# Last phase of a conv-attention-FFN kernel: fp32 squares for the variance, the last addition joined with the lower clip, one block of the second product in fp32

## The edit

Four things change in the last phase. The variance is summed by TensorE from the fp32 squares, in 4 products in place of 8 in bf16; the second square on ScalarE and the subtraction on GpSimd that made the bf16 halves are gone, and the products stand first in TensorE's slot, the variance's copy earlier in VectorE's. The last addition moves from GpSimd to VectorE, in one operation with the lower clip. Of the three blocks of h only two are split into fp16 halves; the third is clipped in fp32 by GpSimd (h_cut) and multiplied in fp32 with a copy of the weights, as the last product into out_ps. The fp32 weights need one more copy in the setup.

```diff
@@ -169,6 +169,7 @@
         BR = 3
         w1 = sb(top, "w1", [CM + BR, HID], F16)
         w2 = sb(top, "w2", [128, HB, C], F16)
+        w2_last = sb(top, "w2_last", [128, C])
         b2 = sb(top, "b2", [C, 1])
 
         with early:
@@ -423,6 +424,7 @@
                 dve.wait_ge(*pe_at("w1_ext"))
                 end("w1", copy(v["w1"][0:CM, :], acc[2][0:CM, 0:HID]))
                 dve.wait_ge(*pe_at("w2T"))
+                copy(v["w2_last"][:, :], acc[3][:, (HB - 1) * C:HB * C])
                 end("w2", copy(v["w2"][:, :, :], acc[3][:, 0:HB * C].rearrange("p (j c) -> p j c", c=C)))
                 end("b1_hi", copy(b1_16[:, 0, :], b1_row[:, 0, :]))
                 end("b1_rest", tt(b1_row[:, 1, :], b1_row[:, 0, :], b1_16[:, 0, :], ALU.subtract))
@@ -1271,7 +1273,6 @@
 
     const, sb, ps, sem = v["const"], v["sb"], v["ps"], v["sem"]
     x4_d, od, w1, w2, b2, BR = v["x4_d"], v["od"], v["w1"], v["w2"], v["b2"], v["BR"]
-    spread16 = v["spread16"][:, :]
     K1 = CM + BR
     GN = QGROUPS * GT
     P2 = GT + 4
@@ -1284,16 +1285,15 @@
         x4 = sb(ctx, "g_x4", [CM, XR, T])
         xf = sb(ctx, "g_xf", [C, FR, T])
         sq = [sb(ctx, f"g_sq{i}", [CM, T]) for i in range(2)]
-        hi = [sb(ctx, f"g_hi{i}", [CM, T], BF16) for i in range(2)]
-        lo = [sb(ctx, f"g_lo{i}", [CM, T], BF16) for i in range(2)]
         var = [sb(ctx, f"g_var{i}", [CH, NCH]) for i in range(2)]
         root = [sb(ctx, f"g_root{i}", [CH, NCH]) for i in range(2)]
         y = [sb(ctx, f"g_y{i}", [CM, T]) for i in range(YR)]
         y_hi = sb(ctx, "g_y_hi", [128, QR, T], F16)
         y_lo = sb(ctx, "g_y_lo", [CM, QR, T], F16)
         h = [sb(ctx, f"g_h{i}", [128, HB, T]) for i in range(2)]
-        h_hi = [sb(ctx, f"g_h_hi{i}", [128, HB, T], F16) for i in range(3)]
-        h_lo = [sb(ctx, f"g_h_lo{i}", [128, HB, T], F16) for i in range(2)]
+        h_hi = [sb(ctx, f"g_h_hi{i}", [128, HB - 1, T], F16) for i in range(3)]
+        h_lo = [sb(ctx, f"g_h_lo{i}", [128, HB - 1, T], F16) for i in range(2)]
+        h_cut = [sb(ctx, f"g_h_cut{i}", [128, T]) for i in range(2)]
         o = sb(ctx, "g_o", [C, OR, T])
         top1 = sb(ctx, "g_top1", [128, 2, GT])
         top2 = sb(ctx, "g_top2", [C, 2, GT])
@@ -1311,12 +1311,12 @@
         xf_in = [sem(ctx, f"g_xf_in{i}") for i in range(FR)]
         stored = [sem(ctx, f"g_stored{i}") for i in range(SQ)]
         ones_set = sem(ctx, "g_ones")
-        n_sq, n_hi, n_lo, n_var, n_cp, n_pw, n_bc, n_y = (
-            sem(ctx, f"gn_{n}") for n in ("sq", "hi", "lo", "var", "cp", "pw", "bc", "y"))
+        n_sq, n_var, n_cp, n_pw, n_bc, n_y = (sem(ctx, f"gn_{n}") for n in ("sq", "var", "cp", "pw", "bc", "y"))
         s_yhi, s_ylo, s_pre, s_top1 = (sem(ctx, f"g_{n}") for n in ("s_yhi", "s_ylo", "s_pre", "s_top1"))
         s_hid, s_h, s_hhi, s_hlo, s_out, s_o, s_top2 = (
             sem(ctx, f"g_{n}") for n in ("s_hid", "s_h", "s_hhi", "s_hlo", "s_out", "s_o", "s_top2"))
-        s_cut1, s_cut2, s_fin = (sem(ctx, f"g_{n}") for n in ("s_cut1", "s_cut2", "s_fin"))
+        s_hcut = sem(ctx, "g_s_hcut")
+        s_cut, s_fin = (sem(ctx, f"g_{n}") for n in ("s_cut", "s_fin"))
         gam, gam_row, gam_top, gam_col, gam_s = (sem(ctx, f"gam_{n}") for n in ("part", "row", "top", "col", "scale"))
 
         def has(n):
@@ -1374,11 +1374,11 @@
                 nc.gpsimd.memset(y_hi[C:128, :, :], 1.0).then_inc(ones_set, 1)
                 pool.wait_ge(ones_set, 1)
                 for s in SLOTS:
-                    n = s - P3
-                    if has(n):
-                        pool.wait_ge(xf_in[n % FR], 16 * (n // FR + 1))
-                        wait(pool, s_cut2, n + 1)
-                        tt(o[:, n % OR, :], o[:, n % OR, :], xf[:, n % FR, :], ALU.add).then_inc(s_fin, 1)
+                    n = s - P2 - 1
+                    if has(n):
+                        wait(pool, s_h, n + 1)
+                        wait(pool, s_out, n - 1)
+                        nc.gpsimd.tensor_scalar(h_cut[n % 2][:, :], h[n % 2][:, HB - 1, :], QCLIP, None, ALU.min).then_inc(s_hcut, 1)
                     n = s - 3
                     if has(n):
                         wait(pool, s_yhi, n + 1)
@@ -1389,11 +1389,6 @@
                         wait(pool, n_cp, n + 1)
                         wait(pool, n_bc, n - 1)
                         tt(root[n % 2][:, :], var[n % 2][:, :], half, ALU.pow).then_inc(n_pw, 1)
-                    n = s
-                    if has(n):
-                        wait(pool, n_hi, n + 1)
-                        wait(pool, n_var, n - 1)
-                        tt(lo[n % 2][:, :], sq[n % 2][:, :], hi[n % 2][:, :], ALU.subtract).then_inc(n_lo, 1)
 
             @block.scalar
             def _(act):
@@ -1414,10 +1409,8 @@
                     n = s
                     if has(n):
                         act.wait_ge(x4_in[n % XR], 32 * (n // XR + 1))
-                        wait(act, n_lo, n - 1)
+                        wait(act, n_var, n - 1)
                         ac(sq[n % 2][:, :], x4[:, n % XR, :], ACT.Square, scale=C ** -0.5).then_inc(n_sq, 1)
-                        wait(act, n_var, n - 1)
-                        ac(hi[n % 2][:, :], x4[:, n % XR, :], ACT.Square, scale=C ** -0.5).then_inc(n_hi, 1)
                     n = s - P2
                     if has(n):
                         g = n // GT
@@ -1425,10 +1418,11 @@
                             act.wait_ge(gam_s, 3 * number[0, g] + 3)
                         wait(act, s_hid, n + 1)
                         wait(act, s_hlo, n - 1)
+                        wait(act, s_hcut, n - 1)
                         ac(h[n % 2][:, :, :], hid_ps[:, :, 0:T], ACT.Gelu, scale=scale1[g % 2][:, 0:1]).then_inc(s_h, 1)
                         wait(act, s_h, n + 1)
                         wait(act, s_out, n - 2)
-                        ac(h_hi[n % 3][:, :, :], h[n % 2][:, :, :], ACT.Copy).then_inc(s_hhi, 1)
+                        ac(h_hi[n % 3][:, :, :], h[n % 2][:, 0:HB - 1, :], ACT.Copy).then_inc(s_hhi, 1)
 
             @block.vector
             def _(dve):
@@ -1463,12 +1457,17 @@
                         reduce(top2[:, (n // GT) % 2, n % GT:n % GT + 1], o[:, n % OR, :], axis=AX.X, op=ALU.max,
                                apply_absolute_value=True).then_inc(s_top2, 1)
                     largest(s - 1, 2)
+                    n = s - 1
+                    if has(n):
+                        wait(dve, n_var, n + 1)
+                        wait(dve, n_pw, n - 1)
+                        ts(var[n % 2][:, :], sm_ps[0:CH, 0:NCH], 0.0, EPS_LN, ALU.max, ALU.add).then_inc(n_cp, 1)
                     n = s - P3
                     if has(n):
                         g = n // GT
                         if n % GT == 0:
                             dve.wait_ge(gam_s, 3 * number[1, g] + 3)
-                        ts(o[:, n % OR, :], o[:, n % OR, :], scale2[g % 2][:, 0:1], QCLIP, ALU.mult, ALU.min).then_inc(s_cut1, 1)
+                        ts(o[:, n % OR, :], o[:, n % OR, :], scale2[g % 2][:, 0:1], QCLIP, ALU.mult, ALU.min).then_inc(s_cut, 1)
                     n = s - 4
                     if has(n):
                         wait(dve, s_pre, n + 1)
@@ -1477,18 +1476,14 @@
                     largest(s, 0)
                     n = s - P3
                     if has(n):
-                        wait(dve, s_cut1, n + 1)
-                        ts(o[:, n % OR, :], o[:, n % OR, :], -QCLIP, None, ALU.max).then_inc(s_cut2, 1)
-                    n = s - 1
-                    if has(n):
-                        wait(dve, n_var, n + 1)
-                        wait(dve, n_pw, n - 1)
-                        ts(var[n % 2][:, :], sm_ps[0:CH, 0:NCH], 0.0, EPS_LN, ALU.max, ALU.add).then_inc(n_cp, 1)
+                        wait(dve, s_cut, n + 1)
+                        dve.wait_ge(xf_in[n % FR], 16 * (n // FR + 1))
+                        stt(o[:, n % OR, :], o[:, n % OR, :], -QCLIP, xf[:, n % FR, :], ALU.max, ALU.add).then_inc(s_fin, 1)
                     n = s - P2 - 1
                     if has(n):
                         wait(dve, s_hhi, n + 1)
                         wait(dve, s_out, n - 1)
-                        stt(h_lo[n % 2][:, :, :], h[n % 2][:, :, :], QCLIP, h_hi[n % 3][:, :, :], ALU.min, ALU.subtract).then_inc(s_hlo, 1)
+                        stt(h_lo[n % 2][:, :, :], h[n % 2][:, 0:HB - 1, :], QCLIP, h_hi[n % 3][:, :, :], ALU.min, ALU.subtract).then_inc(s_hlo, 1)
                     n = s - 2
                     if has(n):
                         wait(dve, n_bc, n + 1)
@@ -1514,6 +1509,15 @@
                         pe.wait_ge(gam_top, i + 1)
                         mm(sm_ps[0:rows, GCOL:GCOL + 1], const("ones")[0:1, 0:rows], gamma_top[:, k:k + 1],
                            start=True, stop=True).then_inc(gam_col, 1)
+                    n = s - 1
+                    if has(n):
+                        wait(pe, n_sq, n + 1)
+                        wait(pe, n_cp, n)
```

(21 more changed lines are left out.)

## The program it belongs to

```python
def _ln_t(v, eps=1e-05):
    m = jnp.mean(v, axis=-1, keepdims=True)
    s = jnp.var(v, axis=-1, keepdims=True)
    return (v - m) / jnp.sqrt(s + eps)

def _quantize_activations_groupwise(x):      # NUM_GROUPS = 5, QB = 128, EPS = 1e-5
    n = x.shape[0]
    gs = n // NUM_GROUPS
    xq = jnp.zeros_like(x)
    for g in range(NUM_GROUPS):
        ag = x[g * gs:(g + 1) * gs]
        gamma = jnp.max(jnp.abs(ag))
        xq = xq.at[g * gs:(g + 1) * gs].set(jnp.clip(ag * QB / (gamma + EPS), -QB + EPS, QB - EPS))
    return xq

def _bitlinear(x, W, b):
    Wb = _binarize_weights_groupwise(W)
    y = jnp.einsum('btc,oc->bto', x, Wb) + b
    return _quantize_activations_groupwise(y)

# the last phase
h = _bitlinear(_ln_t(t), W1, b1)             # 96 -> 384
h = jax.nn.gelu(h, approximate=False)
t = t + _bitlinear(h, W2, b2)                # 384 -> 96
```

## The kernel as it stood

| what | before |
|---|---|
| time, median of 3 | 2685.36 us |
| profiled execution, its own time | 2677.81 us |
| span of that execution | 2676.0 us |
| busy over the span | PE 82%, DVE 63%, ACT 52%, POOL 51% |
| 2000 to 2098 us (no final part yet) | 20 reductions of pre_ps, so 4.9 us a slot |
| 2100 to 2200 us | PE 78.30 us, DVE 85.00, ACT 72.17, POOL 75.95; granted clock 0.88 |
| 2200 to 2300 us | PE 70.59 us, DVE 90.14, ACT 65.97, POOL 76.51; granted clock 0.91 |
| 2230 to 2330 us (all parts) | 14 reductions of pre_ps, so about 7.1 us a slot |
| 2400 to 2500 us | PE 72.95 us, DVE 88.05, ACT 67.05, POOL 77.70; granted clock 0.88 |
| 2580 to 2676 us (no first product any more) | 38 last additions, 14 of the h_lo operation |

### One profiled run, no edit

How to read it: one execution, slowest core, us unless ns; L and a number is a source line. 1 busy time by engine, 2 the same in 40 slices (tenths; PEclk the granted TensorE clock), 3 DMA queues, 4 the chain that set the end, 5 groups by cost and what they waited for, 6 DMA issues and landing times. The chain is left out here.

```text
span 2676.0 us, 37265 instructions
## 1 busy us (share of the span) xinstructions
PE 2190.2 (82%) x12204; PEld 1370.7 (51%) x12204; DVE 1686.1 (63%) x2774; ACT 1386.6 (52%) x1755; POOL 1364.0 (51%) x1140
## 2 busy tenths in 40 slices
PE   3567764489999999999999999998698876677772
PEld 1222221356666766666666676655355544444431
DVE  3569664245555665556655556543257889988888
ACT  0121220146666666666666666654238866666672
POOL 0122322145555555555555555543578877777745
PEclk9988887589999999999999999998559989988896
DMA  2265434101221122211122211100211122222125
GB/s 73 61 146 120 108 74 100 30 1 37 53 53 33 35 53 51 53 50 35 35 53 53 50 35 35 33 16 19 76 43 35 37 74 70 79 71 78 55 83 145
DMA packets 60496, 156.52 MB, mean 58 GB/s; under 512 B 12309, under 2 KB 53850, under 8 KB 53978
## 3 DMA queue, kind: packets, MB, share of 16 engines
q1 hardware_dynamic: 60314, 154.21, 22.1%
HBM read 96.98 MB, written 57.19 MB: 58 GB/s over the span
## 5 line engine op out<-in xcount | busy, mean ns | idle before, releaser
L864 POOL TENSOR_TENSOR root<-var,consts 112x4 f32<-112x4 f32 x112 | 114.1, 1018 | 380.7 <-DVE var L1032 380.7
L1188 PE MATMUL hid_ps<-mid_y,up 98*128 98x448 f32 x672 | 284.0, 559 | 9.0 <-DVE mid_y L1014 6.2
L1249 PE MATMUL yz_ps<-h,down 128*97 128x448 f32 x672 | 274.3, 544 | 1.0 <-DVE x L1038 0.9
L1381 POOL TENSOR_TENSOR g_o<-g_o,g_xf 96x448 f32<-96x448 f32 x105 | 183.5, 1747 | 162.2 <-DVE g_o L1481 162.2
L1506 PE MATMUL g_pre_ps<-g_y_hi,w 100*128 100x448 f16 x315 | 133.0, 422 | 128.5 <-POOL g_y_lo L1386 124.8
L1475 DVE TENSOR_REDUCE g_top<-g_pre_ps 128x1 f32<-128x1344 f32 x105 | 163.5, 1557 | 88.8 <-PE g_pre_ps L1507 88.7
L868 POOL TENSOR_TENSOR lo<-sq,hi 97x448 bf16<-97x448 f32 x112 | 115.9, 1034 | 202.5 <-ACT hi L923 202.5
L928 ACT ACTIVATE sq<-x 97x448 f32<-97x448 f32 x112 | 64.6, 577 | 274.8 <-DVE x L1066 274.8
L912 ACT ACTIVATE h<-hid_ps 128x1344 f32<-128x1344 f32 x112 | 144.7, 1292 | 96.5 <-PE hid_ps L1188 95.6
L1091 PEld LDWEIGHTS x_ps<-consts,root 112*97 112x97 f32 x1344 | 167.7, 166 | 49.6 <-issue 45.1
L1091 PE MATMUL x_ps<-consts,root 112*97 112x112 f32 x1344 | 187.5, 262 | 3.5 <-POOL root L882 2.9
(11 more groups left out here) (250 smaller groups left out, 5842.6 us busy)
## 6 DMA issues: line engine op xcount, KB each, us to landing
p_x<-in_x SPq DMA_DIRECT2D x48, 392.0 KB, 11.8
xc<-conv_stream SPq DMA_DIRECT2D x16, 1176.0 KB
xin<-in_x SPq DMA_DIRECT2D x16, 1176.0 KB
ffn_stream<-x SPq DMA_DIRECT2D x105, 168.0 KB
g_x<-ffn_stream SPq DMA_DIRECT2D x105, 168.0 KB
g_xf<-ffn_stream SPq DMA_DIRECT2D x105, 168.0 KB, 2.6
out<-g_o SPq DMA_DIRECT2D x105, 168.0 KB, 2.5
conv_stream<-p_conv SPq DMA_DIRECT2D x32, 392.0 KB
```

Source lines behind the costliest of these rows:

```text
L1188: last = mm(hid_ps[:, m, 0:T], up[:, 128 * m:128 * m + 128], y2[0:CX, :], start=True, stop=True)
L1249: last = mm(y_ps[0:CM, 0:T], down[:, m, :], h[:, m, :], start=(m == 0), stop=(m == HB - 1))
L1381: tt(o[:, n % OR, :], o[:, n % OR, :], xf[:, n % FR, :], ALU.add).then_inc(s_fin, 1)
```

## Measured

Run time went down by 5.3%.

The changed kernel takes 2543.49 us (median of 4, 2542.11 to 2544.59), the one before 2685.15 us beside it: a ratio of 0.9473, 95% interval 0.9457 to 0.949, 141.7 us less. The time fell, as forecast, but by half again as much as the 95 us forecast, and it lies 1.5 us under the low end of the range. The profiled execution's span is 2541.7 us against 2676.0.

What follows compares the result with a forecast made beforehand. A four-engine loop was taken to bound slots 50 to 106, then VectorE or TensorE; 78, 5, 12 and 5 us less, perhaps 5 us paid for fp32, sum to about 95 us less: 2590 us, between 2545 and 2635 us.

Steps and rivals of the forecast that it cites:

- the 95 us forecast: Whole kernel: the sum of the gains and losses forecast for the last phase's groups of slots, about 95 us less.
- The loop: Slots 50 to 106: lower clip, GpSimd's addition, y_lo, first product, reduction, next clip take 6.8 us; the addition's move breaks it.
- the slots with all parts: Slots 50 to 106, where all parts of the last phase run together: about 7.1 us each before, 78 us less forecast.
- 5.7 us for a slot with all parts: Slots 50 to 106: 5.7 us each once VectorE or TensorE bounds them, 1.4 us less times 56.
- VectorE's part: Slots 50 to 106: VectorE's 6.5 us falls to 5.1 to 5.4 us through shorter upper clip and h_lo, despite the joined clip.
- The first slots: Slots 0 to 25 of the last phase: they lose GpSimd's 1 us of lo, 5 us less.
- The late slots: Slots 107 to 131 gain 12 us as the addition leaves GpSimd; the last ones gain 5 us.
- the final part alone: The last slots, behind slot 131: 5 us less.
- The rival outcome: TensorE at half clock already set the slots; fp32 block adds 0.45 us or more to 105 slots: 2730 us; slower, chance 0.03.

Runs made afterwards that it cites:

- the order alone: The kernel before with GpSimd's last addition put at the end of its slot in place of first, every operation kept: 2637.33 us, ratio 0.9839.

## Afterwards

### Why the prediction was right in direction and cause, and short by a third in size

**The loop was named rightly.** The prediction said that the slots with all parts were held by a loop: the lower clip on VectorE, the addition, then y_lo on GpSimd, the first product on TensorE, its reduction on VectorE, and the next lower clip, 6.8 us where slots took 7.03. Opening this loop by moving the addition to VectorE is the main cause of the outcome: alone it gives 95 of the 142 us. In the kernel before, with GpSimd's addition merely moved to the end of its slot, the time fell from 2678.6 us (the kernel before on that chip) to 2637.3 us with every operation still there. With the addition joined to the lower clip on VectorE, and nothing else changed, it fell to 2583.5 us; this takes the addition's work off GpSimd as well. With the rest of the change but the addition left on GpSimd it was 2745.0 us, slower than before.

**How the gain divides.** The addition's move gives 3.6% (ratio 0.9638). The fp32 variance with its new place, added to that, gives 1.0% (0.954 with all three blocks of h in fp16), the fp32 block of h 0.7% more (0.9473). With the variance's products and copy put back in their old places the full change measured 0.9459, so the new place itself gives nothing. The prediction gave the last two no sizes of their own, but did say that VectorE, then the limit, would be relieved.

**The step that failed: 5.7 us for a slot with all parts; it is 5.14.** TensorE's work was put at 4.9 us at full clock, and regular slots of the kernel after are 4.91 us apart with no gap between products. But the prediction then divided by a granted clock of 0.9, carried over from the kernel before, which gave 5.4 us, and put 0.3 us on top without a reason. The granted clock was 0.98 in that stretch after the change, with TensorE busy 98% of the time. These slots gained 103.9 us where 78 were forecast: 26 of the 47 us that the sum of 95 us missed. The last slots, below, are 12 us more, and the first ones take 12 back. Part of the 4.9 was luck, as errors within TensorE's sum cancelled: the fp32 block costs 0.75 us for 0.38 us of fp16 products (forecast 0.45 more, measured 0.37), and the fp32 variance, forecast to cost as much as before, takes 0.69 us for about 0.4. That is 0.66 us more, not 0.45, but on a start of 4.25 us (4.91 less 0.66) and not 4.4.

**VectorE's part.** VectorE's work was put at 5.1 to 5.4 us a slot, and this too was too much. The upper clip was expected to shrink by half from 1.82 us; it came to 0.75 us, and h_lo to 1.08. VectorE then was busy 95.1 of 100 us with slots of 4.91 us: about 4.7 us a slot. What the durations of single operations add up to is more than the engine's busy time, since each one's record overlaps the next.

**The first slots went the other way.** Slots 4 to 26 were to gain 5 us as GpSimd lost a subtraction; they lost 6.7 us. TensorE runs there at a granted clock of 0.50 (1.2 GHz) and was busy 66.9 of 70 us already before; the fp32 variance filled what was left. The stretch from 1930 to 2000 us, before and then after the change, in the columns stretch, length, busy us of PE, PEld, DVE, ACT, POOL, granted clock, DMA share, GB/s:

```profile
1930.00:2000.00 70.00, 66.92 (x305) 39.15 (x305) 36.71 (x52) 25.64 (x51) 50.84 (x51) 0.50 0.15 43
1930.00:2000.00 70.00, 70.00 (x293) 50.40 (x294) 36.01 (x50) 17.17 (x34) 31.99 (x32) 0.50 0.15 41
```

TensorE is busy all of it after the change, and GpSimd, which the prediction watched, less than half. With the fp32 variance in its old place these slots were as long (4.62 us, against 4.56 in the new place and 4.26 before), so fp32 makes them longer.

**The late slots gained more.** Without new tiles the slots were to gain 12 us and gained 18.2, the final part alone 5 and gained 11.2. Of the 18.2 us the addition's move alone gives 9.5. With the third block of h in fp16 halves again, these slots took 3.70 us against 3.30, so the fp32 block works there, which the prediction had left out. In the last slots the lower clip had taken 1.20 us beside GpSimd's addition (1.59 us a slot), and the one joined operation takes 0.62 us behind the upper clip's 0.44, 1.08 a slot.

**The rival outcome did not come.** "Slower, if TensorE already set the slots" would have needed TensorE busy; in the slots with all parts it was busy 72% before. Only the first slots, at the half clock, were near that case and got longer, by 6.7 us. TensorE is the limit of the slots with all parts now: the next change must count in its work.

### What to carry to other kernels

Where no engine is full (here none was busy over 90% of the stretch), follow the chain over two turns of the loop: an operation that stands first in an in-order engine and waits for the newest result makes everything behind it wait too, and putting it last, or on the engine that made its input, opens the loop; putting it last gained 41 us here with no work saved. Once it is open, the slot comes near the largest engine's work, and each further part of a change has to be priced against that engine in each stage, as the same fp32 products gain where VectorE is full and cost where TensorE is. Do not carry a granted clock from one kernel into the forecast for the next, in which the waits are others: here it went from 0.90 to 0.98. Give the time at both.

### What the runs showed of the hardware

GpSimd's and VectorE's operations take longer beside each other. GpSimd's root, an operation of 112 x 4 elements, takes 1.01 to 1.04 us by itself and 2.42 us where VectorE's joined clip and addition and h_lo run beside it; with h_lo on three blocks, and the root beside both, 3.34 us:

```profile
2204.89 3.34 POOL g_root L1385
```

and VectorE in the same slot of that kernel (all three blocks in fp16 halves):

```profile
2205.28 0.61 DVE L1474 SCALAR_TENSOR_TENSOR g_o<-g_o,g_xf 96x448 f32<-96x448 f32 x1
2205.81 1.55 DVE L1479 SCALAR_TENSOR_TENSOR g_h_lo<-g_h,g_h_hi 128x1344 f16<-128x1344 f32 x1
2207.28 0.61 DVE L1484 TENSOR_TENSOR g_y<-g_x,g_out_ps 97x448 f32<-97x448 f32 x1
```

The root outlasts both operations that read two tiles of SBUF, and its excess of 2.33 us is near their 2.16 us. The Trainium skill, SBUF — State Buffer, section "Who interferes with whom", states that a VectorE instruction with two SBUF inputs contends with a GpSimd instruction that reads SBUF; by that rule, the trace agrees. Seen from the other side, the upper clip takes 0.44 us alone and took 2.12 us in the kernel before, beside y_lo and the root:

```profile
2260.26 2.12 DVE L1471 TENSOR_SCALAR g_o<-g_o,g_scale 96x448 f32<-96x448 f32 x1
2260.24 1.02 POOL L1386 TENSOR_TENSOR g_y_lo<-g_y,g_y_hi 97x448 f16<-97x448 f32 x1
2261.23 1.20 POOL L1391 TENSOR_TENSOR g_root<-g_var,consts 112x4 f32<-112x4 f32 x1
```

The upper clip reads only one tile, and the runs do not show what held it. Its mean is 1.06 us with the addition's move alone and 0.44 us in the kernel with the fp32 variance as well and no clip of h on GpSimd. It is not GpSimd's amount of work alone that decides: with the subtraction back on GpSimd beside the clip of h, and slots of 6.80 us, the mean was 0.47 us. What runs beside the clip matters, and the runs do not separate that from the work saved.

An fp32 product of one column costs far more than its column: the eight records of the variance took 0.69 us at full clock, where the eight bf16 ones took 0.39. At a granted clock of 0.50, with the first product ahead and the root's products behind in both, it was 1.37 us against 0.72.

The granted clock over the slots with all parts was 0.90 before and 0.98 after, but it does not follow TensorE's busy share alone: with the addition's move alone TensorE was busy 80% and the clock 0.98, with the order alone 83% and 0.87. What decides it in these kernels was not settled.
